# Routed experts of a graph and mixture-of-experts kernel: one tile after another, or down products of one tile between up products of the next

## The chip, the core and the metric

The kernel runs on one core of a Trainium2 chip. The core has TensorE (PE: matmuls; PEld: its weight loads), VectorE (DVE), ScalarE (ACT), GpSimd (POOL), and SyncE (SP), which issues transfers. Each engine runs its own instructions in order; between engines only semaphores set an order. The metric is the device time of one execution in microseconds (us); the median of several runs counts.

## The reference

The first half is a layer of a graph network; the second half, which the change is about, is a mixture of experts on its 3125 rows of 256 features, `x`:

```python
xn = layernorm(x)
shared = gelu(xn @ W1s + b1s) @ W2s + b2s           # W1s 256x1024, W2s 1024x256
rw = softmax(xn @ Wr)                               # 8 experts
topw, topi = top_k(rw, 2); topw = topw / sum(topw)
mask = sum(one_hot(topi, 8) * topw[..., None], -2)
h = gelu(einsum('bsd,edf->bsef', xn, W1p) + b1p)    # expert e: 256x1024
priv = einsum('bsef,efd->bsed', h, W2p) + b2p       # expert e: 1024x256
out = x + shared + einsum('bsed,bse->bsd', priv, mask)
```

The kernel computes `priv` only for the two experts that a row chooses.

## The kernel before

The kernel runs five blocks one after another: nodes, edges, update, shared expert, routed experts. The change touches the last one, `routed_block`, alone. There, rows are sorted by expert in DRAM (`slots_d`, each row with its number and its gate), in tiles of 256 rows (`TOK`); an expert has at least three tiles, and these inputs make 29 in all. Tile counts are read at run time (`counts_i`).

Every float32 product is made of three products of float32r halves: a matrix is split into `hi`, its rounded copy, and `lo`, the rest. The hidden layer has eight slices (`FC`) of 128 features. For each tile:

- SP loads its rows into the single buffer `rows` (`x_slot_tile` in the trace; line 1679), once `meta_done` says that the buffer may be overwritten.
- PE turns the rows (`turn`, line 1837, four transposes into `q_psX`), ACT copies them to `xf` (line 1735), DVE splits them into `xhi` (1768) and `xlo` (1770).
- PE makes all eight up products (line 1259, six matmuls each, 48 in all, into four buffers `q_psA`); ACT applies Gelu to each (1729); DVE casts to `hhi` (1777) and subtracts to `hlo` (1781).
- PE makes all eight down products (line 1266, six matmuls each, into `q_psB`); between the fourth and the fifth it turns the next tile's rows.
- DVE splits the next tile's columns (`split_x`), and then adds the bias (1800), applies the gate (1803) and puts the result into `ob`, one buffer for each half of a tile. It waits for `ob_free` first.
- POOL adds each half to the output rows by an indirect DMA (1705) and waits until it has landed (1709) before it starts the next half and sets `ob_free`.

During the first two tiles of an expert ACT and DVE also split the next expert's weights in eight pieces (`whi` 1751, `wlo` 1818), four pieces in each tile. When the last piece is done, SP loads the weights of the expert after that into `raw` (two transfers of 1 MB, line 1225 and the one after it); SP then goes on with the rows of the expert's further tiles, on the same queue. Experts run as a loop over pairs with the last two behind it; tiles from the third on run in a loop of their own (`further`).

Of the kernel before, what the change touches and what calls it, by code (L numbers as in the profile page):

```python
# [1591 lines left out]
def routed_block(nc, v):  # L1592
# [4 lines left out]
    with ExitStack() as ctx:  # L1597
# [10 lines left out]
        meta = sb("q_meta", [P, SUB, 2], I32)  # L1608
        index = [sb(f"q_index{m}", [P, 1], I32) for m in range(SUB)]
        xf = sb("q_xf", [P, KC, TOK])  # L1610
        xhi = sb("q_xhi", [P, KC, TOK], F32R)
        xlo = sb("q_xlo", [P, KC, TOK], F32R)
# [3 lines left out]
        b1_st = sb("q_b1", [P, FC])  # L1616
        b2_st = sb("q_b2", [P, FEAT])
# [3 lines left out]
        psB = [pb(f"q_psB{i}") for i in range(SUB)]  # L1621
# [3 lines left out]
        rows_in, added, w_go = v["slot_in"], sem("q_added"), sem("q_w_go")  # L1625
        add_go, ob_free, b1_done, b2_done = sem("q_add_go"), sem("q_ob_free"), sem("q_b1_done"), sem("q_b2_done")
        turned, xf_done = sem("q_turned"), sem("q_xf_done")
        begun = sem("q_begun")
# [4 lines left out]

        def experts(eng, expert):

            def one(e, h):
                n = eng.value_load(counts_i[0:1, at(e)], min_val=LEAST, max_val=TILES)  # L1640
                first = eng.value_load(counts_i[0:1, at(e + EXPERTS)], min_val=0, max_val=TILES - LEAST)  # L1641
                expert(e, h, n, first)

            with eng.Fori(0, EXPERTS // 2 - 1) as pair:
                one(pair * 2, 0)
                one(pair * 2 + 1, 1)
            one(EXPERTS - 2, 0)
            one(EXPERTS - 1, 1)

        def further(eng, n, first, tile):  # L1650

            with eng.Fori(2, n) as i:
                tile(nc.s_assert_within(first + i, 0, TILES - 1, skip_runtime_bounds_check_because=
                                        "the experts' tiles add up to TILES at most"))

        def second(first):
            return nc.s_assert_within(first + 1, 0, TILES - 1, skip_runtime_bounds_check_because=
                                      "every expert has its first two tiles")

        def splits_next(e):  # L1660

            return not (isinstance(e, int) and e == EXPERTS - 1)

        def piece(w, n):
            width = (KC * HID + FC * FEAT) // PIECES
            return w[:, n * width:(n + 1) * width]
# [5 lines left out]
        @block.sync  # L1672
        def _(sp):
            def load_rows(s):

                first_row = sp.snap((s + 1) * TOK)

                sp.wait_ge(meta_done, s + 1)
                sp.dma_start(rows[:], slots_d[at(first_row, TOK), :].rearrange("(m p) f -> p m f", p=P)
                             ).then_inc(rows_in, 16)  # L1680

            def expert(e, h, n, first):
                load_rows(first)
                load_rows(second(first))
                if not isinstance(e, int):
# [6 lines left out]
            experts(sp, expert)  # L1692

        @block.gpsimd
        def _(pool):
            pool.sem_inc(ob_free, SUB)
# [3 lines left out]
            def tile(s):  # L1700
                for m in range(SUB):
                    pool.wait_ge(ob_done, s * SUB + m + 1 + SUB)
# [8 lines left out]
            def expert(e, h, n, first):  # L1711
                tile(first)
                tile(second(first))
                further(pool, n, first, tile)

            experts(pool, expert)

        @block.scalar
        def _(act):
            act.sem_inc(gelu_done, 4)  # L1720
            act.wait_ge(turned, 1)
            nc.scalar.activation(xf[:].rearrange("p k n -> p (k n)"), psX[:], ACT.Copy).then_inc(xf_done, 1)

            def tile(s, after=None, pieces=0):
                for f in range(FC):
# [3 lines left out]
                    nc.scalar.activation(hf[f][:], psA[f % 4][:, 0:TOK], ACT.Gelu, bias=b1_st[:, f:f + 1]  # L1729
                                         ).then_inc(gelu_done, 1)  # L1730
                    if after is not None and f % 2 == 1:
                        after(pieces + f // 2)
                act.wait_ge(turned, s + 2)
                act.wait_ge(xlo_done, s + 1)
                nc.scalar.activation(xf[:].rearrange("p k n -> p (k n)"), psX[:], ACT.Copy).then_inc(xf_done, 1)

            def expert(e, h, n, first):

                act.wait_ge(gelu_done, first * FC + 4)
                nc.scalar.activation(b1_st[:], b1_sb[:, at(e + 1), :].rearrange("p o f -> p (o f)"), ACT.Copy  # L1740
                                     ).then_inc(b1_done, 1)
                act.wait_ge(b1_done, e + 1)

                def split(f):

                    if f == 0:

                        act.wait_ge(down_done, first * SUB + SUB)

                        act.wait_ge(w_in, e * 32 + 32 * 3)  # L1750
                    nc.scalar.activation(piece(whi[h], f), piece(raw, f), ACT.Copy).then_inc(whi_done, 1)

                tile(first, split if splits_next(e) else None, 0)
                tile(second(first), split if splits_next(e) else None, PIECES // 2)
                act.sem_inc(begun, 1)
                further(act, n, first, tile)

            experts(act, expert)

        @block.vector  # L1760
        def _(dve):
            dve.sem_inc(hlo_done, FC)
            dve.sem_inc(ob_done, SUB)

            def split_x(s):

                dve.wait_ge(xf_done, s + 1)
                nc.vector.tensor_copy(xhi[:], xf[:]).then_inc(xhi_done, 1)
                dve.wait_ge(xhi_done, s + 1)
                nc.vector.tensor_tensor(xlo[:], xf[:], xhi[:].bitcast(F32), ALU.subtract).then_inc(xlo_done, 1)  # L1770

            split_x(0)
            nc.vector.tensor_copy(meta[:], rows[:, :, FEAT:ROW].bitcast(I32)).then_inc(meta_done, 1)

# [9 lines left out]
            def tile(s, after=None, pieces=0):  # L1784
                dve.wait_ge(down_done, s * SUB + SUB)
                high(s, 0)
                for f in range(FC):
# [3 lines left out]
                    if after is not None and f % 2 == 1:  # L1791
                        after(pieces + f // 2)

                split_x(s + 1)

                dve.wait_ge(ob_free, s * SUB + SUB)
                for m in range(SUB):
                    dve.wait_ge(down_done, s * SUB + m + 1 + SUB)
                    nc.vector.tensor_copy(index[m][:], meta[:, m, 0:1])  # L1799
                    nc.vector.tensor_tensor(biased[:, m, :], psB[m][:, 0:FEAT], b2_st[:], ALU.add  # L1800
                                            ).then_inc(biased_done, 1)
                    dve.wait_ge(biased_done, s * SUB + m + 1)
                    nc.vector.tensor_scalar(ob[m][:], biased[:, m, :], meta[:, m, 1:2].bitcast(F32), None, ALU.mult  # L1803
                                            ).then_inc(ob_done, 1)
                dve.wait_ge(ob_done, s * SUB + SUB + SUB)
# [117 lines left out]
```

## Time and profile before

| | us |
|---|---|
| median of 3 runs (lowest, highest) | 1535.57 (1532.69, 1537.29) |
| the profiled execution | 1527.47 |
| its span, first to last instruction | 1525.5 |
| PE's part of the routed stage in it | 1119.4 to 1510.4 |

In the rows below, times are us from the start of the span unless they are marked ns. Busy time is the time in which an engine executes; an engine that waits for a semaphore is idle. The profile names who ended each wait. A matmul lasts longer than the distance to the next one, because matmuls overlap. The granted clock (PEclk) is a share of full speed: 1.00 is 2.4 GHz, 0.50 is 1.2 GHz.

### The profile page before, as it was taken

Reading aid. Unit: us, or ns where it says so; the run is one execution under the profiler, and the core shown is the slowest. Engines: PE = TensorE matmul, PEld = TensorE weight load, DVE = VectorE, ACT = ScalarE, POOL = GpSimd, SP = SyncE. Lnnn points to the kernel's source line nnn. Section 1 sums busy time; section 2 is a strip of 40 time slices with the busy share of each in tenths; the row PEclk is TensorE's granted clock in tenths of the full one; section 3 lists DMA queues with packets and bytes.
Section 4 is the critical chain, followed back from the end, with each engine's and each line's share of the span. In section 5 each row is a group of like instructions: output and inputs, shape, how many; then the busy total and the mean of one; then the engine's idle time right before and its main releaser. Section 6 shows DMA issues by size and latency. Waiting matters only on the chain. (4 is left out here: it accounts for less than half of the span.)

```text
span 1525.5 us, 30800 instructions
## 1 busy us (share of the span) xinstructions
PE 1242.2 (81%) x8929; PEld 1036.3 (68%) x8930; DVE 781.7 (51%) x1903; ACT 721.1 (47%) x2362; POOL 577.6 (38%) x595
## 2 busy tenths in 40 slices
PE   4638888788887878876789788979889989798996
PEld 3416566565665656655557566968889889798995
DVE  6504445444445344435357476623356657566764
ACT  4605556455556455546458357433333344343432
POOL 3354554554454545554541000363212324233322
PEclk9758878787888777889979897988999999899998
DMA  4332332333232333333333447454333433333222
GB/s 147 103 94 80 100 86 82 84 93 83 79 100 76 96 79 86 89 87 84 91 80 110 128 174 239 134 182 152 128 95 93 98 77 70 74 88 93 43 46 35
DMA packets 118076, 150.92 MB, mean 99 GB/s; under 512 B 29502, under 2 KB 97246, under 8 KB 117888
## 3 DMA queue, kind: packets, MB, share of 16 engines
q0 software_dynamic: 29568, 65.62, 17.8%
q1 hardware_dynamic: 84528, 81.22, 17.4%
q10 hardware_dynamic: 3920, 3.41, 0.7%
q8 instruction: 22, 0.36, 0.1%
q14 instruction: 38, 0.31, 0.1%
HBM read 104.55 MB, written 45.63 MB: 98 GB/s over the span
## 5 line engine op out<-in xcount | busy, mean ns | idle before, releaser
L706 PE MATMUL psY<-prod,hots 128*64 128x128 f32 x2352 | 382.1, 321 | 67.4 <-issue 66.1
L706 PEld LDWEIGHTS psY<-prod,hots 128*64 128x64 f32 x2352 | 326.0, 164 | 104.0 <-issue 103.8
L563 ACT ACTIVATE hots<-hot,sh_st 128x64 f32<-128x64 f32 x1568 | 384.8, 334 | 0.2 <-issue 0.2
L702 PE MATMUL psY<-prod,hots 128*64 128x256 f32 x784 | 285.5, 477 | 40.5 <-issue 29.1
L538 POOL DMA_INDIRECT x_wlo<-h_tab,src_sb x224 | 215.3, 961 | 210.4 <-DVE prod L610 142.9
L621 DVE SCALAR_TENSOR_TENSOR y_sb<-psY,mask,y_sb 128x256 f32 x196 | 85.7, 479 | 384.7 <-remote 357.6
L1705 POOL DMA_INDIRECT out_rows<-q_ob,q_index x58 | 123.3, 2125 | 310.3 <-DVE q_ob L1803 208.5
L538 POOL DMA_INDIRECT rows<-h_tab,src_sb x168 | 161.1, 959 | 164.3 <-DVE prod L610 115.7
L552 ACT ACTIVATE hid<-psE 128x256 f32<-128x256 f32 x98 | 37.1, 379 | 364.0 <-remote 320.2
L690 PE MATMUL psW<-fc_w,hid 64*128 64x256 f32 x784 | 143.7, 447 | 37.1 <-issue 36.7
L1729 ACT ACTIVATE q_hf<-q_psA,q_b 128x256 f32<-128x256 f32 x232 | 109.7, 473 | 109.5 <-PE q_psA L1259 106.2
L1266 PE MATMUL q_psB<-x_whi,q_hhi 128*128 128x256 f32 x464 | 140.0, 302 | 25.9 <-DVE q_hlo L1781 25.9
L702 PEld LDWEIGHTS psY<-prod,hots 128*64 128x64 f32 x784 | 96.4, 157 | 91.4 <-issue 80.9
L690 PEld LDWEIGHTS psW<-fc_w,hid 64*128 64x128 f32 x784 | 80.8, 207 | 90.6 <-issue 77.1
L1266 PE MATMUL q_psB<-x_whi,q_hlo 128*128 128x256 f32 x464 | 135.5, 292 | 0.0
L1266 PE MATMUL q_psB<-x_wlo,q_hhi 128*128 128x256 f32 x464 | 135.4, 292 | 0.0
L1259 PE MATMUL q_psA<-q_xhi,x_whi 128*128 128x256 f32 x464 | 132.3, 285 | 3.4 <-DVE q_xlo L1770 2.6
L1259 PE MATMUL q_psA<-q_xlo,x_whi 128*128 128x256 f32 x464 | 131.0, 282 | 0.0
L1259 PE MATMUL q_psA<-q_xhi,x_wlo 128*128 128x256 f32 x464 | 130.8, 282 | 0.0
L1266 PEld LDWEIGHTS q_psB<-x_whi,q_hhi 128*128 128x128 f32 x464 | 92.4, 199 | 28.6 <-issue 27.9
L681 PE MATMUL psE<-e_st,w 16*128 16x256 f32 x196 | 79.0, 484 | 28.2 <-DMA e_st<-in_ele_t 22.6
L1781 DVE TENSOR_TENSOR q_hlo<-q_hf,q_hhi 128x256 fp32r<-128x256 f32 x232 | 94.1, 416 | 0.0
(209 smaller groups left out, 2267.7 us busy)
## 6 DMA issues: line engine op xcount, KB each, us to landing
x_raw<-in_w SPq DMA_DIRECT2D x18, 1024.0 KB
slots_d<-blank SPq DMA_DIRECT2D x49, 258.0 KB
x_slot_tile<-slots_d SPq DMA_DIRECT2D x30, 258.0 KB, 2.7
s_row<-xn_d SPq DMA_DIRECT2D x50, 128.0 KB
x_wlo<-h_tab,src_sb POOLq DMA_INDIRECT x224
x_sb<-in_x SPq DMA_DIRECT2D x5, 640.0 KB, 5.9
h_tab<-x_sb ACTq DMA_DIRECT2D x5, 640.0 KB, 3.3
u_x<-in_x SPq DMA_DIRECT2D x5, 640.0 KB, 7.2
```

Of the source, the lines that this page charges most:

```text
L538: pool.indirect_dma_start(out=rows[t % RING][:, c, :, :].rearrange("p a u -> p (a u)"), out_offset=None, in_=h_tab, in_offset=bass.Indirec ...
L563: ins = nc.scalar.activation(hots[p][:, c, n, :], hot[p][:, c, :], ACT.Copy, scale=sh_st[p][:, 4 * c + n:4 * c + n + 1])
L621: ins = nc.vector.scalar_tensor_tensor(out=acc, in0=psY[p][:, 0:FEAT], scalar=mask[:, half, at(j)], in1=acc, op0=ALU.mult, op1=ALU.add)
L681: nc.tensor.matmul(psE[p][:, 0:PART], w0[:], e_st[p][:], start=True, stop=True).then_inc(hid_done, 1)
L690: ins = nc.tensor.matmul(psW[p][:, c, :, :], hid[p][part, P * (c % 2):P * (c % 2) + P], fc_w[part, :, :], start=True, stop=True)
L702: nc.tensor.matmul(psY[p][0:SPAN, 0:FEAT], hots[p][:, c, 0, :], prod[p][:, c, 0:4, :].rearrange("p a u -> p (a u)"), start=(c == 0), stop= ...
L706: ins = nc.tensor.matmul(side[:, k::3 - k, :][:, 0:2, :], hots[p][:, c, k + 1, :], prod[p][:, c, 4::k + 1, :][:, 0:2, :], start=(c == 0 an ...
L1259: ins = nc.tensor.matmul(ps, w1_part(w, k, f), x(k), start=(n == 0), stop=(n == len(terms) - 1))
L1266: ins = nc.tensor.matmul(ps, h, w2_part(w, f), start=(f == 0 and n == 0), stop=(f == FC - 1 and n == 2))
L1705: pool.indirect_dma_start(out=out, out_offset=bass.IndirectOffsetOnAxis(ap=index[m][:], axis=0), in_=ob[m][:], in_offset=None, compute_op= ...
L1729: nc.scalar.activation(hf[f][:], psA[f % 4][:, 0:TOK], ACT.Gelu, bias=b1_st[:, f:f + 1]).then_inc(gelu_done, 1)
L1781: nc.vector.tensor_tensor(hlo[:, f, :], hf[f][:], hhi[:, f, :].bitcast(F32), ALU.subtract).then_inc(hlo_done, 1)
```

## The change

Only `routed_block` changes. What it does:

- **PE.** `tile(s)` now goes through eight slots. In slot f it makes down product f of the tile before (`down`) and then up product f of tile s. After the third up product it turns the rows of tile s+1. After the last tile the eight down products of that tile stand alone.
- **DVE.** `output` of a tile (bias, gate, `ob`) runs two tiles later, after the second `lo` of that tile. `split_x(s+1)` runs after the sixth `lo` of tile s, and copies the rows' numbers and gates to a ring of four `meta` buffers, which frees `rows`.
- **Buffers.** `xhi`, `xlo` and `q_psB` have two sides, chosen by the tile's number at run time. `ob` is still one buffer for each half.
- **Weights.** The eight pieces are split one after each slice of an expert's second tile.
- **Experts** are written out one after another, with constant indices; staged copies of the biases (`q_b1`, `q_b2`) are gone.

```diff
-            def load_rows(s):
-                first_row = sp.snap((s + 1) * TOK)
-                sp.wait_ge(meta_done, s + 1)
...
+            def load_next(s):
+                row = sp.snap((s + 1) * TOK)
+                sp.wait_ge(meta_done, s + 1 + 2)
+                sp.dma_start(rows[:], slots_d[at(row, TOK), :].rearrange("(m p) f -> p m f", p=P)).then_inc(rows_in, 16)
+
+            for e in range(EXPERTS):
+                n, first = extent(sp, e)
+                load_next(first)
+                load_next(within(first + 1))
+                if e + 3 <= EXPERTS:
                     sp.wait_ge(wlo_done, (e + 1) * PIECES + 2)
                     sp.sem_inc(w_go, 1)
                     load_weights(sp, raw, w1, w2, e + 3, w_in)
-                further(sp, n, first, load_rows)
+                further(sp, n, first, load_next)
...
+            def output(ahead, e):
+                side = dve.snap(ahead % 2)
+                slot = dve.snap((ahead + 2) % 4)
+                dve.wait_ge(meta_done, ahead + 1)
+                dve.wait_ge(ob_free, ahead * SUB + SUB)
+                dve.wait_ge(down_done, ahead + 1)
+                for m in range(SUB):
+                    nc.vector.tensor_copy(index[m][:], meta[:, at(slot), m, 0:1].rearrange("p o c -> p (o c)"))
+                    nc.vector.tensor_tensor(biased[:, m, :], psB[:, at(side), m, :].rearrange("p o f -> p (o f)"),
+                                            b2_sb[:, e + 1, :], ALU.add).then_inc(biased_done, 1)
+                for m in range(SUB):
+                    dve.wait_ge(biased_done, ahead * SUB + m + 1)
+                    nc.vector.tensor_scalar(ob[m][:], biased[:, m, :],
+                                            meta[:, at(slot), m, 1:2].rearrange("p o c -> p (o c)").bitcast(F32),
+                                            None, ALU.mult).then_inc(ob_done, 1)
+
+            def tile(s, e, done=None, after=None):
                 high(s, 0)
                 for f in range(FC):
                     if f + 1 < FC:
                         high(s, f + 1)
                     low(s, f)
-                    if after is not None and f % 2 == 1:
-                        after(pieces + f // 2)
-                split_x(s + 1)
...
+                    if f == 1 and done is not None:
+                        output(*done)
+                    if f == 5:
+                        split_x(s + 1)
+                    if after is not None:
+                        after(f)
...
+            def down(s, e, f, side):
+                h = e % 2
+                pe.wait_ge(hlo_done, s * FC + f + 1 + FC)
+                if f == 0:
+                    pe.wait_ge(ob_done, s * SUB + SUB)
...
+            def tile(s, e, done=None):
+                h = e % 2
+                side = pe.snap(s % 2)
+                if done is not None:
+                    done_side = pe.snap(done[0] % 2)
+                for f in range(FC):
+                    if done is not None:
+                        down(*done, f, done_side)
+                    if f == 0:
+                        pe.wait_ge(xlo_done, s + 2)
+                    pe.wait_ge(gelu_done, s * FC + f + 1)
+                    up_product(nc, psA[f % 4][:, 0:TOK], whi[1 - h], wlo[1 - h],
...
+                    if f == 2:
+                        turn(s + 1)
```

How the instructions stand at three places, as compiled. First SP's queue at the end of an expert's second tile, before: the weights (`x_raw`), then the rows of the tile after the third.

```order
L1679 ISA [waits q_meta_done]
L1679 DMA x_slot_tile<-slots_d 128x2x258
L1687 ISA
L1225 ISA [waits wlo_done]
L1225 DMA x_raw<-in_w 128x2x1024
L1227 DMA x_raw<-in_w 128x8x256
L1652 UNCONDITIONAL_BRANCH
L1652 ISA
L1679 ISA [waits q_meta_done]
L1679 DMA x_slot_tile<-slots_d 128x2x258
```

SP's queue at the same place in the changed kernel:

```order
L1660 ISA [waits q_meta_done]
L1660 DMA x_slot_tile<-slots_d 128x2x258
L1225 DMA x_raw<-in_w 128x2x1024 [waits wlo_done]
L1227 DMA x_raw<-in_w 128x8x256
L1642 UNCONDITIONAL_BRANCH
L1642 ISA
L1660 ISA [waits q_meta_done]
L1660 DMA x_slot_tile<-slots_d 128x2x258
```

The order on SP is the same in both; what moved is the place on PE at which these rows are turned. PE before, where it turns the next tile's rows (`slot_in` says that they have landed): behind all up products and four of the eight down products.

```order
L1266 MATMUL q_psB<-x_whi,q_hhi 128x256
L1266 MATMUL q_psB<-x_wlo,q_hhi 128x256
L1266 MATMUL q_psB<-x_whi,q_hlo 128x256
L1859 REGISTER_ALU
L1834 ISA [waits q_xf_done,q_hlo_done]
L1837 MATMUL q_psX<-ident,x_slot_tile 128x128 [waits slot_in]
L1837 MATMUL q_psX<-ident,x_slot_tile 128x128 x3
L1266 MATMUL q_psB<-x_whi,q_hhi 128x256
L1266 MATMUL q_psB<-x_wlo,q_hhi 128x256
```

PE in the changed kernel, at the turn: the third up product ahead of it, the fourth down product (of the tile before) behind it.

```order
L1259 MATMUL q_psA<-q_xhi,x_whi 128x256
L1259 MATMUL q_psA<-q_xlo,x_whi 128x256
L1259 MATMUL q_psA<-q_xhi,x_wlo 128x256
L1827 REGISTER_ALU
L1832 MATMUL q_psX<-ident,x_slot_tile 128x128 [waits q_xlo_done,slot_in]
L1832 MATMUL q_psX<-ident,x_slot_tile 128x128 x3
L1839 REGISTER_ALU
L1845 MATMUL q_psB<-x_whi,q_hhi 128x256 [waits q_hlo_done]
L1845 MATMUL q_psB<-x_wlo,q_hhi 128x256
```

The turn moved from the middle of the down products to the third of eight slots. DVE before, at the end of a tile in the loop: the columns are split behind the last `hlo`, while PE makes down products.

```order
L1777 CAST q_hhi<-q_hf 128x256 [waits q_gelu_done]
L1781 TENSOR_TENSOR q_hlo<-q_hf,q_hhi 128x256 [waits q_hhi_done] x2
L1767 REGISTER_ALU
L1768 CAST q_xhi<-q_xf 128x512 [waits q_xf_done]
L1770 TENSOR_TENSOR q_xlo<-q_xf,q_xhi 128x512 [waits q_xhi_done]
L1798 REGISTER_ALU [waits q_ob_free]
L1799 COPY q_index<-q_meta 128x1 [waits q_down_done]
```

DVE in the changed kernel, from the seventh cast of a tile (its Gelu is the one of the seventh up product) to the tile's end:

```order
L1766 CAST q_hhi<-q_hf 128x256 [waits q_gelu_done]
L1770 TENSOR_TENSOR q_hlo<-q_hf,q_hhi 128x256 [waits q_hhi_done]
L1754 ISA [waits q_xf_done]
L1754 COPY q_xhi<-q_xf 128x512
L1756 ISA
L1756 COPY q_meta<-x_slot_tile 128x4
L1760 REGISTER_ALU [waits q_xhi_done]
L1760 TENSOR_TENSOR q_xlo<-q_xf,q_xhi 128x512
L1765 REGISTER_ALU
L1766 CAST q_hhi<-q_hf 128x256 [waits q_gelu_done]
L1770 TENSOR_TENSOR q_hlo<-q_hf,q_hhi 128x256 [waits q_hhi_done] x2
```

The split of the columns moved ahead of the last two slices and stands behind a cast that waits for the seventh Gelu.

## Rows read from the trace of the kernel before

**Rows 1.** Windows: stretch, length, busy us (instructions) of PE to POOL, PEclk, DMA, GB/s

```profile
1119.40:1510.40 391.00, 363.33 (x2900) 357.55 (x2900) 251.48 (x784) 153.47 (x324) 120.15 (x56) 0.96 0.34 75
1393.40:1399.00 5.60, 5.57 (x26) 5.57 (x27) 3.46 (x13) 0.00 (x0) 1.65 (x1) 0.50 0.38 70
1463.00:1510.00 47.00, 47.00 (x399) 47.00 (x399) 30.88 (x101) 17.56 (x36) 13.76 (x8) 1.00 0.28 46
```

**Rows 2.** Chain of waits, a late tile: start us, us, what, count

```profile
1474.93 5.63 PE q_psA L1259 x48
1480.56 2.88 PE q_psB L1266 x24
1483.44 0.44 PE q_psX L1837 x4
...
1486.75 5.63 PE q_psA L1259 x48
```

**Rows 3.** Tile view of out_rows, 1100 to 1526: durations ns min/median/max; landing us

```profile
L1705 POOL DMA_INDIRECT out_rows<-q_ob,q_index x58: 1549/1550/5923, 1134.3 to 1516.4; - x58
...
DMA to landing us min/median/max: 3.7/4.1/10.3
```

**Rows 4.** Waits in 1115 to 1525: who waited for whom, us in total, times, longest

```profile
DVE q_index L1799 <- POOLq L1709: 62.1, 18, 7.7
...
PE q_psB L1266 <- DVE q_hlo L1781: 25.9, 9, 5.0
```

**Rows 5.** Chain of waits behind one stall of PE

```profile
1393.43 5.49 PE q_psB L1266 x24
```

**Rows 6.** Timeline of SP at the start of the routed stage: start us, issue us

```profile
1114.28 0.38 SPq L1225 DMA_DIRECT2D x_raw<-in_w  x1
...
1115.22 0.58 SPq L1344 DMA_DIRECT2D out_rows<-s_ob  x1
1119.56 0.40 SPq L1679 DMA_DIRECT2D x_slot_tile<-slots_d  x1
```

**Rows 7.** Tile view of x_slot_tile, 1118 to 1524: its 29 loads

```profile
DMA to landing us min/median/max: 2.6/2.8/6.2
```

**Rows 8.** Timeline of SP at a later load of weights

```profile
1142.04 0.37 SPq L1225 DMA_DIRECT2D x_raw<-in_w  x1
```

**Rows 9.** DMA engines from 1142 to 1152: busy tenths in 40 slices

```profile
DMA  0000990589999999979999999999999920000000
```

**Rows 10.** Groups of instructions, 1100 to 1525: busy us, mean ns; idle before

```profile
L1818 DVE TENSOR_TENSOR x_wlo<-x_raw,x_whi 128x512 fp32r<-128x512 f32 x56 | 38.4, 685 | 0.0
```

**Rows 11.** Timeline of PE, ACT and DVE: an up product's last matmul, what follows

```profile
1501.82 0.28 PE L1259 MATMUL q_psA<-q_xhi,x_wlo 128*128 128x256 f32 x1
...
1502.14 0.47 ACT L1729 ACTIVATE q_hf<-q_psA,q_b 128x256 f32<-128x256 f32 x1 [0.23 <-PE q_psA L1259]
...
1502.65 0.30 DVE L1777 CAST q_hhi<-q_hf 128x256 fp32r<-128x256 f32 x1
1502.85 0.42 DVE L1781 TENSOR_TENSOR q_hlo<-q_hf,q_hhi 128x256 fp32r<-128x256 f32 x1
```

**Rows 12.** Chain of waits at the start of the stage

```profile
1118.14 0.44 DVE q_xhi L1768
...
1118.61 0.70 DVE q_xlo L1770
...
1119.43 7.34 PE q_psA L1259 x48
```

**Rows 13.** Chain of waits at the end of the program

```profile
1511.78 3.71 DMA out_rows<-q_ob,q_index
...
1516.44 1.55 POOL out_rows L1705
```

**Rows 14.** Timeline of POOL and DVE: an add beside the split of weights

```profile
1178.79 5.74 POOL L1705 DMA_INDIRECT out_rows<-q_ob,q_index  x1 [3.55 <-DMA out_rows<-q_ob,q_index]
...
1183.14 0.69 DVE L1770 TENSOR_TENSOR q_xlo<-q_xf,q_xhi 128x512 fp32r<-128x512 f32 x1
```

More of the change, by code:

```diff
@@ L1632, in routed_block, with within, extent @@
         block = ctx.enter_context(nc.Block())
[L1637 to L1648, printed above, removed]
+        def within(value):
+            return nc.s_assert_within(value, 0, TILES - 1, skip_runtime_bounds_check_because=
+                                      "the experts' tiles add up to TILES at most")
+        def extent(eng, e):
+            n = eng.value_load(counts_i[0:1, e:e + 1], min_val=LEAST, max_val=TILES)
+            first = eng.value_load(counts_i[0:1, EXPERTS + e:EXPERTS + e + 1], min_val=LEAST * e, max_val=TILES - LEAST)
+            return n, first
         def further(eng, n, first, tile):
             with eng.Fori(2, n) as i:
[L1653 to L1662, printed above, removed]
+                tile(within(first + i))
         def piece(w, n):
-            width = (KC * HID + FC * FEAT) // PIECES
+            width = WW // PIECES
             return w[:, n * width:(n + 1) * width]
@@ L1709, in tile @@
                     pool.sem_inc(ob_free, 1)
-            def expert(e, h, n, first):
+            for e in range(EXPERTS):
+                n, first = extent(pool, e)
                 tile(first)
-                tile(second(first))
+                tile(within(first + 1))
                 further(pool, n, first, tile)
-            experts(pool, expert)
         @block.scalar
@@ L1817, in split @@
+                    if f == 5:
+                        split_x(s + 1)
+                    if after is not None:
+                        after(f)
+            split_x(0)
+            for e in range(EXPERTS):
+                n, first = extent(dve, e)
+                def split(f, e=e):
                     dve.wait_ge(whi_done, e * PIECES + f + 1 + 2)
-                    nc.vector.tensor_tensor(piece(wlo[h], f), piece(raw, f), piece(whi[h], f).bitcast(F32),
+                    nc.vector.tensor_tensor(piece(wlo[e % 2], f), piece(raw, f), piece(whi[e % 2], f).bitcast(F32),
@@ L1826, in _ @@
-            experts(dve, expert)
+                further(dve, n, first, lambda s, e=e: tile(s, e, (s, e)))
+            output(first + n, EXPERTS - 1)
+            output(first + n + 1, EXPERTS - 1)
         @block.tensor
         def _(pe):
-            pe.sem_inc(down_done, SUB)
             def turn(s):
                 pe.wait_ge(rows_in, (s + 1) * 16)
+                pe.wait_ge(xlo_done, s + 1)
                 for k in range(KC):
@@ L1871, in _ @@
-            experts(pe, expert)
+                tile(first, e, (within(first - 1), e - 1) if e > 0 else None)
+                tile(within(first + 1), e, (first, e))
+                further(pe, n, first, lambda s, e=e: tile(s, e, (within(s - 1), e)))
+            last = within(first + n - 1)
+            side = pe.snap(last % 2)
+            for f in range(FC):
+                down(last, EXPERTS - 1, f, side)
 def kernel(**inputs):
```

151 lines of the change are left out of this document (61 added, 90 removed).

## Prediction

> **What bounds the kernel now.** I read the windows first [rows 1]. PE's part of the routed stage takes 391.0 us; PE is busy for 363.3 of them, at a mean granted clock of 0.96. In its last 47 us PE is never idle and the clock is 1.00. The chain of waits shows one tile of that stretch [rows 2]: 48 up products in 5.63 us, 24 down products in 2.88, the turn in 0.44, 24 more down products; from 1474.93 to 1486.75 that is 11.82 us. There are 58 adds, two per tile [rows 3], so 29 tiles, and 29 x 11.82 = 342.8 us is the floor. The other 48.2 us of the stage are stalls of PE and slow matmuls behind them. The waits view says who causes them [rows 4]: DVE waits 62.1 us, in 18 waits, for POOL's adds to free `ob`, and PE then waits 25.9 us, in 9 waits of up to 5.0, for the `hlo` that DVE could not make meanwhile. After one of these stalls 24 down products took 5.49 us instead of 2.88 [rows 5], at a clock of 0.50 [rows 1]. So a serial chain add, DVE, PE takes turns with a PE at its floor. At most 48 us can be won in the stage.
>
> **The change part by part.** A slot is a down product (5.76 / 8 = 0.72 us) and an up product (5.63 / 8 = 0.70): 1.42. I add to the floor what PE will wait for.
>
> *The old stalls* go: `hlo` of a tile is now wanted a whole tile after its Gelu, about 11 us, and DVE's wait for `ob_free` comes once per tile with PE a tile ahead. All 48.2 us leave the sum.
>
> *Rows behind weights.* SP still issues an expert's 2 MB of weights ahead of the rows of the tile after its third, in the same queue. At the start of the stage the trace has this case [rows 6]: rows issued at 1119.56, behind two loads and a store issued from 1114.28, landed 6.2 us later, the longest of 29 loads whose median is 2.8 [rows 7]; that is at 1125.76. The queue gave 2.1 MB + 0.66 + 0.26 in the 10.5 us from about 1115.3 (first data 1.0 after the issue), so the rows wait for what is ahead of them. A later load was issued at 1142.04 [rows 8] and keeps the DMA engines busy from 1143.0 to 1150.25 (slices 5 to 33 of 0.25 us) [rows 9]. Weights and rows, 2.36 MB, at the first rate need 8.3 us: the rows land 1.0 + 8.3 = 9.3 us after SP issues the weights.
> When is that? Let X be the end of the expert's second tile on PE. All eight pieces are split in that tile; the last one follows the last Gelu. The Gelu is done at X + 0.7, then DVE has a cast (0.2), a subtraction (0.4), a piece (0.7), a subtraction and a piece: X + 3.1 at the earliest [rows 10, 11]. DVE's work in such a tile is 8 x 1.3 us, 1.9 for the output and 1.1 for the columns, 13.4, more than PE's tile, so I put it about 1 us later: X + 4.0 with SP's wait. The rows land at X + 13.3. PE wants them after three slots, at X + 4.3, or 4.8 with the wait of the next paragraph but one: it stalls 8.5 us, in order, with everything behind it. Before, the turn stood behind all up products and half of the down products, and the weights were through by then: no wait of PE for rows is in the trace there. Six experts load weights: 6 x 8.5 = 51 us. Bounds: split done at X + 3.1 to 4.6, landing 9.0 to 10.0 later: 7.3 to 9.8 each, 44 to 59.
> The Trainium skill (DMA: Bandwidth & Descriptors, Queues, rings and completion order) says that a DMA engine takes the descriptors of one queue in ring order, which the 6.2 us bear out. It also says that completion is not first in, first out for an issuing engine; if these rows overtook the weights that way, the sum would be that of the second rival.
>
> *The first turn.* Rows of the second tile landed at 1125.76. The first tile has no down products, so they are wanted three up products after 1119.43 [rows 12], at 1121.5: 4.2 us.
>
> *A new loop.* The next tile's `xlo` now hangs on the seventh Gelu. From the end of the seventh up product (1501.94, one step of 0.12 after its last matmul) Gelu starts 0.20 later and takes 0.47, the cast starts 0.04 later, the subtraction 0.20 after it and takes 0.42 [rows 11]; then `xhi` 0.44, 0.03, `xlo` 0.70, and 0.12 until PE starts [rows 12]: 2.62 us. PE meanwhile has 0.72 + 0.70 + 0.72 = 2.14 to do. It waits 0.48 in each tile. Addresses chosen at run time add register steps of unknown length; overlap of neighbours on DVE takes up to 0.2 away. 0.3 to 0.8, taken 0.5, x 28 = 14 us (8 to 22). A tile is then 12.3 us.
>
> *Clock.* Behind a long stall PE ran slow: +2.6 us after one [rows 5, 2], +1.7 at the start (7.34 instead of 5.63) [rows 12, 2], and after short stalls nothing. Seven long stalls at 1.5: 10.5 us (0 to 18).
>
> *Adds.* A tile's two adds take 4.7 us (1511.78 to 1516.44) [rows 13] plus a landing of 4.1 [rows 3], and 1.9 for DVE's output and the wake-ups: 10.7 a tile, hidden behind 12.3. If that cover goes, see the first rival.
>
> *The end.* Before, the program ends 15.1 us after PE (PE 1510.4, span 1525.5) [rows 1]. Now the outputs of the last two tiles come after PE's work, and `ob` is still single. From the start of the last tile, the output two tiles back comes at 5.5, its adds are through at 16.2, the next at 26.9, the last at 37.6. PE is done at 12.3 + 5.8 = 18.1; so 19.5, and then the same 5.0 that follow the last landing (1516.44 + 4.1) now: 24.5. That is 9.4 more (7 to 11).
>
> *The rest* I cost at nothing: writing experts out saves DVE reloads of its loop, which ended in stalls counted above; value loads lie beside PE's queued matmuls; the staged biases (16 small copies) were off PE's path.
>
> **Sum.** 342.8 + 51 + 4.2 + 14 + 10.5 = 422.5 us against 391.0: +31.5; with the end +41. The profiled execution's 1527.47 would become 1568.4; it lay 8.1 below the median of the runs, and I add to the median: 1577 us. With all terms at their lower ends +15 (1551), at their upper ends +66 (1602).
>
> **Rivals.**
> *First: the adds become the bound (slower still).* An add that began at 1178.79 took 5.74 us instead of 1.55: DVE worked without a break until 1183.83, and the add ended 0.7 us after that [rows 14, 3]. If DVE is late after a splitting tile, it works without a break behind `output`, and the tile's first add waits for the break. With some 3.5 us more a tile takes 14.2 instead of 12.3, on the 18 or so tiles that have no stall for rows: +34, 1611 us. Against it: six of seven splitting tiles are followed by an 8.5 us stall of PE, in which POOL and DVE catch up.
> The Trainium skill (SBUF — State Buffer, on the shared port pair of DVE and GpSimd) lets the loser wait for the whole instruction of the other; held for one instruction of 0.69 us, the add would have taken some 2.3 us and this rival would cost nothing. The 5.74 us row speaks for more than one.
> *Second: rows are not held behind the weights (not slower).* If they landed 2.8 us after their issue, 0.9 behind the weights', it would be at X + 7.7: stalls of 2.9, 17 instead of 51, and 6 less for the clock: 1537, no change that can be told (about 0.3%, 4.6 us, is what a measurement of this kernel can tell). The forecast turns when stall and slow matmuls cost 3.2 us per expert instead of 10. Against it: the 6.2 us.
> *Third: faster.* If the weights were out of the queue before the rows are wanted, only the first turn, the loop and the end would stay: 361.0 + 9.4 against 391.0, -20.6, 1515. The split would have to end some 8 us earlier; its pieces are tied to the Gelus of the second tile, so I see no way.
>
> **How the numbers follow.** Forecast 0.76, first rival 0.10, second 0.08, third 0.06. The second lies on both sides of no change. Faster 0.08, same 0.05, slower 0.87. The range leaves out the two fast rivals and the end of the first: 1548 to 1612.
>
> **What would show it.** PE waiting at the turn for `x_slot_tile`: six waits of 7 to 10 us and one of 4; six row loads that take over 8 us to land; a wait of about 0.5 us for `q_xlo` in every tile; waits for `q_hlo` gone; PE's stage at about 422 us and 24 us behind it. The forecast is wrong if row loads land in 3 us, if VectorE ends the split before PE ends the tile, or if PE waits for `q_ob` all the time.

## The result, and the profile after

The changed kernel takes 1581.0 us (median of 10 runs, 1562.64 to 1584.57) against 1533.13 us of the kernel before (10 runs): a ratio of 1.0307, 95% interval 1.0267 to 1.0348. The forecast was 1577 us (1548 to 1612), slower. The profiled execution has a span of 1580.9 us.

The waits of TensorE in the changed kernel's routed stage, and the window of its part of the stage (columns as in [rows 1, 4]):

```profile
PE q_psX L1832 <- DMA x_slot_tile<-slots_d: 51.9, 7, 9.0
DVE q_index L1781 <- POOLq L1692: 23.2, 6, 6.0
...
PE q_psA L1259 <- DVE q_xlo L1760: 16.3, 29, 2.1
```

```profile
1125.80:1554.70 428.90, 362.86 (x2900) 354.96 (x2900) 248.32 (x771) 153.00 (x317) 102.63 (x54) 0.93 0.32 68
```

TensorE has the same 2900 matmuls and is busy for the same time as before [rows 1], but its part of the stage takes 429.0 us instead of 391.0. The waits for `hlo` of [rows 4] are gone, and VectorE waits 23 us for the adds instead of 62. In their place stand two waits that the kernel before did not have: for the rows at the turn (L1832) and for `q_xlo` (L1760). The tile view of `x_slot_tile` from 1140 on puts the wait for rows at 50.0 us in 6 times. This is the first of the six, in the chain of waits and on SP:

```profile
1152.28 0.69 DVE x_wlo L1811
...
1153.05 0.38 SPq L1225
...
1154.30 7.44 DMA x_slot_tile<-slots_d
...
1161.79 1.12 PE q_psX L1832 x4
1162.90 1.28 PE q_psB L1845 x6
```

```profile
1153.05 0.38 SPq L1225 DMA_DIRECT2D x_raw<-in_w  x1
1153.48 0.46 SPq L1227 DMA_DIRECT2D x_raw<-in_w  x1
1154.30 0.38 SPq L1660 DMA_DIRECT2D x_slot_tile<-slots_d  x1
```

VectorE ends the last piece, SP issues the weights and then the rows, the rows arrive 8.7 us after the weights' issue, and TensorE, which wanted them at 1154.40, turns them at 1161.79. The work behind the wait is slow: six matmuls in 1.28 us instead of 0.72. The window 1161.8 to 1165.2 has a granted clock of 0.56:

```profile
1161.80:1165.20 3.40, 3.40 (x18) 3.40 (x19) 0.00 (x0) 0.00 (x0) 1.58 (x1) 0.56 0.01 1
```

An ordinary tile, in the chain of waits (start, us, what):

```profile
1475.59 0.97 PE q_psA L1259 x6
...
1485.56 0.48 ACT q_hf L1716
...
1486.07 0.13 DVE q_hhi L1766
...
1486.69 0.34 DVE q_xhi L1754
1487.03 0.08 DVE q_meta L1756
...
1487.15 0.70 DVE q_xlo L1760
1487.86 0.28 issue
1488.13 0.97 PE q_psA L1259 x6
1489.10 0.72 PE q_psB L1845 x6
```

From the seventh Gelu on the path runs over ACT and DVE and back to TensorE. From one first up product to the next it is 1475.59 to 1488.13, 12.54 us, against 11.82 of matmuls. The first matmul behind the wait, on PE's timeline:

```profile
1488.13 0.38 PE L1259 MATMUL q_psA<-q_xhi,x_whi 128*128 x1 [0.48 <-DVE q_xlo L1760]
```

The adds, by the tile view of `out_rows`, and the end of the program in the chain of waits:

```profile
L1688 POOL DMA_INDIRECT out_rows<-q_ob,q_index x58: 1550/1552/4912, 1157.6 to 1571.8; - x58
...
DMA to landing us min/median/max: 3.7/3.9/8.3
```

```profile
1556.25 3.79 DMA out_rows<-q_ob,q_index
...
1571.81 1.55 POOL out_rows L1688
```

TensorE ends at 1554.73; four more adds follow, one after another, and the span ends 26.2 us behind TensorE (15.1 before).

Where the time went, in the two profiled executions:

| | forecast | measured |
|---|---|---|
| six stalls for rows, with the slow matmuls behind | 60 (51 + 6 x 1.5) | 62.0 (waits 50.0) |
| first tile: turn and slow matmuls | 5.7 (4.2 + 1.5) | 5.4 |
| loop over `xlo` | 14 (0.5 x 28) | 19 (0.72 in each of 27 tiles) |
| TensorE's part of the stage | 422.5 | 429.0 (391.0 before) |
| behind TensorE | 24.5 | 26.2 (15.1 before) |

The six tiles with a stall last 21.6 to 23.4 us from first up product to first up product; less 12.54 each they give 9.0, 10.5, 10.7, 10.9, 10.7 and 10.2, together 62.0. The first tile takes 12.24 us instead of 6.79 (5.63 + 0.44 + one down product of 0.72). Outside the change the two executions differ by 6.3 us: the first up product begins at 1125.78 instead of 1119.43 [rows 12].

### The profile page after: what moved, and what is told of

Same layout as the page of the kernel before. It is cut to its first block and busy times, and to the rows that moved or that the text cites. A ratio compares the mean times of both kernels' runs of the same rounds, so it can differ in the third digit from the quotient of the medians.

```text
span 1580.9 us, 30993 instructions
## 1 busy us (share of the span) xinstructions
PE 1247.2 (79%) x8929; PEld 1037.9 (66%) x8929; DVE 779.4 (49%) x1895; ACT 720.5 (46%) x2353; POOL 564.6 (36%) x594
## 5 line engine op out<-in xcount | busy, mean ns | idle before, releaser
L706 PE MATMUL psY<-prod,hots 128*64 128x128 f32 x2352 | 388.9, 322 | 82.2 <-issue 81.0
L702 PE MATMUL psY<-prod,hots 128*64 128x256 f32 x784 | 287.9, 481 | 42.6 <-issue 33.6
L1688 POOL DMA_INDIRECT out_rows<-q_ob,q_index x58 | 108.8, 1876 | 373.6 <-DVE q_ob L1786 276.9
L1716 ACT ACTIVATE q_hf<-q_psA,x_b 128x256 f32<-128x256 f32 x232 | 110.3, 476 | 272.5 <-PE q_psA L1259 272.4
L1259 PE MATMUL q_psA<-q_xhi,x_whi 128*128 x464 | 135.7, 292 | 16.3 <-DVE q_xlo L1760 16.3
L1766 DVE CAST q_hhi<-q_hf 128x256 fp32r<-128x256 f32 x232 | 71.6, 309 | 155.1 <-ACT q_hf L1716 154.7
L1845 PE MATMUL q_psB<-x_whi,q_hhi 128*128 128x256 f32 x464 | 135.7, 293 | 0.0
L1259 PE MATMUL q_psA<-q_xlo,x_whi 128*128 x464 | 132.6, 286 | 0.0
L1259 PE MATMUL q_psA<-q_xhi,x_wlo 128*128 x464 | 132.2, 285 | 0.0
L1259 PEld LDWEIGHTS q_psA<-q_xhi,x_whi 128*128 128x128 f32 x464 | 90.4, 195 | 22.1 <-issue 22.1
```

The lines of the kernel that those rows point to most:

```text
L702: nc.tensor.matmul(psY[p][0:SPAN, 0:FEAT], hots[p][:, c, 0, :], prod[p][:, c, 0:4, :].rearrange("p a u -> p (a u)"), start=(c == 0), stop= ...
L706: ins = nc.tensor.matmul(side[:, k::3 - k, :][:, 0:2, :], hots[p][:, c, k + 1, :], prod[p][:, c, 4::k + 1, :][:, 0:2, :], start=(c == 0 an ...
L1259: ins = nc.tensor.matmul(ps, w1_part(w, k, f), x(k), start=(n == 0), stop=(n == len(terms) - 1))
L1688: pool.indirect_dma_start(out=out, out_offset=bass.IndirectOffsetOnAxis(ap=index[m][:], axis=0), in_=ob[m][:], in_offset=None, compute_op= ...
L1766: nc.vector.tensor_copy(hhi[:, f, :], hf[f][:]).then_inc(hhi_done, 1)
L1845: ins = nc.tensor.matmul(psB[:, at(side), m, :].rearrange("p o f -> p (o f)"), a[:, f, P * m:P * m + P], w2_part(w, f), start=(f == 0 and ...
```

## The experiments

The theory: the rows that stand behind 2 MB of weights cost 62 us, the loop over `xlo` about 19, and the adds are hidden. The rival that mattered is the prediction's first: the adds are the next bound. Below, "part" is TensorE's part of the routed stage (first up product to last matmul), "end" what follows it, both in the one profiled execution of each run; ratios are against the kernel before on the same chip. The first tile alone, whose matmuls begin slow, lasts 11.6 to 15.2 us in these executions, so 2 or 3 us of difference between two parts show nothing.

| run | part | end | ratio (95% interval) |
|---|---|---|---|
| before | 391.0 | 15.1 | 1 |
| changed | 429.0 | 26.2 | 1.0307 (1.0267 to 1.0348) |
| rows ahead | 403.5 | 25.5 | 1.0134 (1.0075 to 1.0193) |
| columns split early | 413.8 | 29.6 | 1.0249 (1.0194 to 1.0303) |
| both | 389.4 | 30.8 | 1.0041 (1.0004 to 1.0078) |
| rows on another queue | 431.7 | 25.8 | 1.0288 (1.0224 to 1.0353) |
| rows between the weights | 415.6 | 26.0 | 1.0224 (1.0178 to 1.0269) |
| both, no adds | 348.7 | 2.4 | 0.9598 (0.9557 to 0.9638) |
| both, output in halves | 346.8 | 23.1 | 0.9749 (0.9716 to 0.9782) |
| before, wait by halves | 383.2 | 15.0 | 0.9951 (0.9893 to 1.0008) |
| changed, output in halves | 433.4 | 23.4 | 1.0319 (1.0243 to 1.0395) |
| halves and early split, rows behind | 413.6 | 24.2 | 1.0234 (1.0152 to 1.0315) |
| halves and rows ahead, split late | 371.4 | 23.7 | 0.9918 (0.9879 to 0.9956) |

**Rows ahead of the weights.**

```diff
...
-                load_next(first)
-                load_next(within(first + 1))
...
-                    load_weights(sp, raw, w1, w2, e + 3, w_in)
-                further(sp, n, first, load_next)
+            for s in range(3):
+                load_next(s)
...
+                load_weights(sp, raw, w1, w2, e + 3, w_in)
+                with sp.Fori(0, n) as i:
+                    load_next(within(first + i + 3))
...
```

> The changed kernel, with one thing moved on SP: the rows of the tile after an expert's third are issued ahead of the next weights instead of behind them (the same transfers, the same queue). Theory (rows wait behind 2 MB of weights): the six waits of TensorE at the turn, 7.4 to 9.0 us each, go, and with them the slow matmuls behind them: the six tiles with a stall lasted 62 us longer than their neighbours together. 1581 - 62 = 1519 us, which is 0.99 of the kernel before; no wait for x_slot_tile over 1 us after the first tile. Rival (the adds become the bound once PE no longer waits, the prediction's first rival): some 18 tiles at 14.2 instead of 12.5 us, 1519 + 31 = 1550 us, with waits of VectorE for q_ob and of TensorE for q_hlo. Rival (the rows are late because the stage before or DVE frees their buffer late): the six waits stay, 1581.

The six stalls are gone, but only 25.5 of the 62 us are won. The waits of this run:

```profile
DVE q_index L1784 <- POOLq L1695: 47.3, 14, 6.9
...
PE q_psA L1259 <- DVE q_xlo L1763: 34.8, 28, 4.8
...
PE q_psX L1835 <- DMA x_slot_tile<-slots_d: 1.8, 1, 1.8
```

and its chain of waits in a tile that splits weights and the one after it:

```profile
1246.20 7.12 DMA out_rows<-q_ob,q_index
...
1254.27 7.74 DMA out_rows<-q_ob,q_index
...
1264.33 5.72 DMA out_rows<-q_ob,q_index
```

TensorE waits for rows once, at the start. VectorE's wait for the adds has doubled, from 23 to 47 us, and the wait for `q_xlo`, which stands behind it on VectorE, from 16 to 35. At this place the adds themselves are the longest chain. So the rival holds: a ratio of 1.0134 is 1554 us on the scale of 1533, and the rival said 1550.

**Columns split a slice earlier.**

```diff
-                    if f == 5:
+                    if f == 4:
                         split_x(s + 1)
```

> The changed kernel, with one thing moved on VectorE: the next tile's columns are split after the fifth slice instead of the sixth, so that xlo no longer hangs on the seventh Gelu. Theory (a loop Gelu, cast, subtraction, xhi, xlo, first up product sets the tile's period): the waits of TensorE for q_xlo go, and with them 0.72 us in each of 27 tiles (a tile without a stall takes 12.54 us from its first up product to the next tile's, against 11.82 us of matmuls), 19 us; TensorE then comes to the turn 0.7 us earlier and waits there so much longer, six times, 4 us. 1581 - 19 + 4 = 1566 us. Rival (the 0.72 us are the price of the alternating order itself): the waits for q_xlo go, but tiles still take 12.5 us, 1581.

```profile
PE q_psX L1832 <- DMA x_slot_tile<-slots_d: 54.3, 7, 9.1
...
PE q_psA L1259 <- DVE q_xlo L1760: 4.2, 6, 2.1
```

The waits for `q_xlo` are gone but for the start and the last tiles, and undisturbed tiles take 11.7 to 12.0 us (turn to turn) instead of 12.5; the last five, in which such waits remain, 12.2 to 12.5. The alternating order itself costs nothing. TensorE's part is 15.2 us shorter (19 - 4 = 15 expected), and the end 3.4 longer, since the adds did not become faster.

**Both.** The two edits above together.

> Both moves of the two runs before together. If the two causes are all that keeps TensorE from its floor, their gains add up, without the 4 us that the stalls took back: 1581 - 62 - 19 = 1500 us, 0.978 of the kernel before, and a tile takes 11.8 to 12.0 us. Rival (the adds become the bound): an output and its two adds take 10.7 us when VectorE leaves gaps, and an add took 4.9 us in eight-slice stretches without a gap, so some 18 tiles at 14 us: 1500 + 40 = 1540 us, with waits for q_ob.

```profile
DVE q_index L1784 <- POOLq L1695: 63.3, 21, 8.1
```

The rival again: TensorE's part is 389.4 us, hardly better than in the kernel before, and the ratio of 1.0041 is 1539 us on the scale of 1533, where the rival said 1540. VectorE waits 63 us for the adds, as much as before the change [rows 4]. This is one of the long pieces, in the chain of waits, with SP's issues beside it:

```profile
1186.55 7.12 DMA out_rows<-q_ob,q_index
...
1194.62 8.19 DMA out_rows<-q_ob,q_index
...
1202.89 0.13 DVEq L1784
...
1207.63 1.64 PE q_psA L1259 x6
```

```profile
1194.48 0.38 SPq L1225 DMA_DIRECT2D x_raw<-in_w  x1
1194.91 0.95 SPq L1227 DMA_DIRECT2D x_raw<-in_w  x1
```

A tile's two adds took 16.3 us here, more than a tile: the first was slow on POOL (4.65 us), the second was issued in the same moment as 2 MB of weights and landed 8.19 us later. VectorE stood before `ob_free` meanwhile, and TensorE got neither `ob_done` nor `xlo`. The slow add on POOL, and what VectorE did beside it:

```profile
1186.55 4.65 POOL L1691 DMA_INDIRECT out_rows<-q_ob,q_index  x1 [4.96 <-DVE q_ob L1789]
```

```profile
1189.67 0.17 DVE L1759 COPY q_meta<-x_slot_tile 128x4 int32 x1
1189.88 0.69 DVE L1763 TENSOR_TENSOR q_xlo<-q_xf,q_xhi 128x512 f32 x1
```

VectorE's only pause beside this add is the 0.04 us ahead of 1189.88, and the add ends 1.32 us after it. All 17 adds of this run that took over 2.2 us ended 1.30 to 1.32 us after VectorE's first pause, of 0.04 or 0.05 us.

**Rows on another queue.** ScalarE issues the rows of the tile after an expert's third, behind a semaphore that SP sets after issuing the weights.

```diff
...
+                if e + 3 <= EXPERTS:
+                    act.wait_ge(w_go, e + 1)
+                    act.wait_ge(meta_done, first + 5)
+                    act.dma_start(rows[:], slots_d[at(act.snap((first + 3) * TOK), TOK), :].rearrange(
+                        "(m p) f -> p m f", p=P)).then_inc(rows_in, 16)
```

> The changed kernel, with the rows of the tile after an expert's third issued by ScalarE on its own queue, as soon as SP has issued the two transfers of weights: the same moment as in the changed kernel, another queue. Theory (the order within SP's queue holds them): they land 3 to 4 us after their issue, beside the weights, and TensorE waits some 3 us at the turn instead of 8.3: 1581 - 6 x 5.4 = 1549 us. Rival (not the queue's order: the weights keep the DMA engines busy, and rows that move meanwhile are as late in any queue): rows land 7 to 9 us after their issue, 1575 to 1581 us.

```profile
1145.10 7.30 DMA x_slot_tile<-slots_d
...
1152.44 1.11 PE q_psX L1840 x4
```

The rows, issued 1.2 us after the weights, still take 7.3 us here, and 7.3 to 8.4 in the six cases. The DMA view of this run by queue (packets, MB, share of 16 engines), first from 1145.1 to 1148.6, then from 1148.6 to 1152.1; q1 is SP's queue, q10 ScalarE's:

```profile
q1 hardware_dynamic: 385, 1.14, 86.3%
```

```profile
q1 hardware_dynamic: 919, 0.93, 79.0%
q10 hardware_dynamic: 272, 0.26, 23.0%
```

In the first stretch SP's queue moved the first transfer of weights and ScalarE's queue nothing; in the second both moved together, and the rows ended with the weights. In all six cases the rows' first data came 3.7 to 4.0 us after their issue. The order within SP's queue is therefore not what holds the rows. The rival is right: the weights keep the engines, whichever queue the rows are in. The six tiles with a stall are together only 0.6 us shorter than in the changed kernel; that TensorE's part is longer (431.7 us) comes from the first tile, 15.2 us instead of 12.2.

**Rows between the two transfers of weights.**

```diff
                 sp.dma_start(raw[:, 0:KC * HID] ... w1 ...).then_inc(w_in, 16)
+                load_next(within(first + 2))
                 sp.dma_start(raw[:, KC * HID:] ... w2 ...).then_inc(w_in, 16)
```

> The changed kernel, with one thing moved on SP: the rows of the tile after an expert's third are issued between the two 1 MB transfers of weights, on the same queue. This halves what is ahead of them. Theory (the rows come when the data issued before them has been moved): the first transfer lands 5.0 us after its issue, the rows 1.0 to 1.5 later, so 6.3 us after the weights' issue instead of 9.6 (mean of six); the six waits at the turn shrink from 8.3 to about 5.0 us, 6 x 3.3 = 20 us, 1561 us, and up to half of it is given back by the adds, as in the run with the rows ahead of all weights (33 us of 62): 1561 to 1571. Rival (the rows are late for another reason, and the run with the rows ahead only gained because they were issued 4 us earlier): waits of 8 us, 1581.

```profile
1171.33 0.38 SPq L1668
...
1171.98 5.18 DMA x_slot_tile<-slots_d
...
1177.21 1.11 PE q_psX L1839 x4
```

With half of the bytes ahead the rows came 5.8 us after the weights' issue, and the six waits are 4.6 to 6.7 us, 5.4 on average (5.0 expected). The wait follows the bytes issued ahead. TensorE's part is 13.4 us shorter, less than 6 x 3.0: a stall cost 2.4 us beyond its wait instead of 2.0, and the first tile took 13.6 us instead of 12.2. That the adds took some back, as expected, is not shown: VectorE waited 25.7 us for them, against 23.2.

**Both, without adds.** The two moves again; the kernel leaves out the 58 adds.

```diff
-                    pool.indirect_dma_start(
-                        out=out, out_offset=bass.IndirectOffsetOnAxis(ap=index[m][:], axis=0),
-                        in_=ob[m][:], in_offset=None, compute_op=ALU.add).then_inc(added, 16)
-                    pool.wait_ge(added, (s * SUB + m + 1) * 16)
```

> Both moves (rows ahead of the weights, columns split a slice earlier), and the 58 indirect transfers that add the routed experts' results to the output left out: the results are computed, put into ob and dropped. It shows what the adds cost. Theory (with the stalls for rows gone the chain of add, landing, add, VectorE's wait for ob sets the pace): TensorE's part falls from 389 us to 343 to 352 (29 tiles at 11.82 to 12.0, and 4 at the start), the 31 us behind it to about 6: 1535 - 41 - 25 = 1469 us (1463 to 1478). Rival (VectorE's own work in the tiles that split weights, 13.4 us by the prediction against 11.8, or the clock is what is left): TensorE's part stays over 365 us, 1485 us or more.

```profile
1146.40:1495.10 348.70, 345.72 (x2900) 344.61 (x2900) 243.31 (x775) 152.97 (x317) 0.00 (x0) 0.98 0.21 64
```

The part falls to 348.7 us, 5.9 above the floor of 342.8: the first tile takes 14.4 us instead of 6.8, and the tiles behind it 11.76 on average, a little less than 11.82. On the scale of 1533 us the ratio is 1471, as expected. Neither VectorE's work in the tiles that split weights nor the clock is left as a bound. What lay between 389.4 and 348.7 us was the adds.

**Both, and the output in halves.**

```diff
-                dve.wait_ge(ob_free, ahead * SUB + SUB)
                 dve.wait_ge(down_done, ahead + 1)
-                for m in range(SUB):
+                for m in halves:
+                    dve.wait_ge(ob_free, ahead * SUB + m + 1)
...
-                    if f == 1 and done is not None:
-                        output(*done)
+                    if f in (1, 3) and done is not None:
+                        output(*done, [f // 2])
...
```

> Both moves, and the output of a tile in two: VectorE waits for ob_free of one half at a time, makes the first half of the output behind the second slice and the second half behind the fourth. The two halves' buffers now stand in for each other: one is filled while the other is being added. Theory (the chain of VectorE's wait, output and two adds in series sets the pace): the chain loses VectorE's 1.9 us and the wait of the first half for the second, 9.3 us a tile when adds are undisturbed; two tiles around a load of weights need 7.1 + 8.3 + 5.4 + 3.8 = 24.6 us of adds against 23.7 of matmuls. TensorE's part falls from 389 to 350 to 365 us, 1496 to 1511 us, 0.98 to 0.99 of the kernel before. Rival (the adds alone, slowed by VectorE's unbroken work and by the weights, are longer than the tiles): 1525 to 1535.

The window of TensorE's part, and the adds in the tile view:

```profile
1143.10:1490.00 346.90, 344.20 (x2900) 342.62 (x2900) 252.74 (x775) 152.80 (x317) 87.99 (x55) 0.99 0.39 85
```

```profile
L1691 POOL DMA_INDIRECT out_rows<-q_ob,q_index x58: 1549/1549/2027, 1173.5 to 1504.0; - x58
...
DMA to landing us min/median/max: 3.6/3.8/7.1
```

All adds are still there, and TensorE is as fast as without them. This version beats both kernels: 1514.62 us against 1551.26 in the same runs, a ratio of 0.9749. It did better than expected (350 to 365 us), and the expectation had not counted that the adds themselves became faster: none takes over 2.03 us on POOL, where 17 of 58 took more than 2.2 in the run with both. Two adds in flight at once, which might shorten the end, were not tried.

**The kernel before, waiting by halves.** The same wait in `before`, at its old place.

> The kernel before, with one thing changed: VectorE waits for ob_free of one half at a time, and so fills the first half of ob while the second half of the tile before is still being added. It asks whether the gain of the run with halves needs the interleaved products. Theory (it does): VectorE still stands at the end of each tile until the second add of the tile before has landed, and with it the next tile's hlo; the chain of adds loses at most VectorE's 1.9 us in the 9 tiles in which TensorE waited, and some of the slow matmuls behind; 0 to 20 us of the 48 us that lie above the floor of 342.8, a ratio of 0.987 to 1.0. Rival (the wait for both halves was the whole trouble before, too): TensorE's part falls from 391 to under 355 us, a ratio under 0.98.

```profile
DVE q_index L1799 <- POOLq L1709: 42.8, 16, 6.6
...
PE q_psB L1266 <- DVE q_hlo L1781: 21.5, 8, 4.0
```

7.8 us are won of the 48 above the floor, and the interval reaches 1.0008. The wait by halves alone is not the gain. In the old order VectorE's `hlo` is still wanted at once.

**The changed kernel with the output in halves alone.**

> The changed kernel, with the output in halves alone: the rows stay behind the weights and the columns are split after the sixth slice. It asks what the chain of adds costs while the other two causes stand. Theory (the adds are hidden behind the stalls and the loop): TensorE's part stays at 425 to 431 us, and only the end gains about 3 us (26.2 to 23.1); ratio 1.026 to 1.031. Rival (the adds and the other two causes add up, 40 us as between the run with both moves and the one with halves): 1550 us, ratio 1.005 to 1.01.

No gain: the part is 433.4 us, a little more than expected (1.8 us of it in the first tile), the end 23.4. VectorE waits 1.8 us for the adds instead of 23, and TensorE gains nothing by it. In the changed kernel the adds are hidden, as the prediction had them.

**The best version with one of its three edits undone.** First the rows behind the weights again:

> The run with halves (rows ahead, columns split early, output in halves), with the first of the three undone: the rows stand behind the weights again. Theory (with adds and loop out of the way the six stalls cost all that the prediction gave them, 10 us each, since nothing is hidden behind them any more): TensorE's part rises from 346.8 to 407 to 413 us, ratio 0.975 + 0.041 = 1.016. Rival (the stalls never cost more than the 33 us that their removal gained in the changed kernel): 380 us, ratio 0.996.

```profile
PE q_psX L1834 <- DMA x_slot_tile<-slots_d: 55.3, 7, 9.9
```

The part rises by 66.8 us (60 to 66 expected), 1.5 of it in the first tile. Then the columns split late again:

> The run with halves, with the second of the three undone: the columns are split after the sixth slice again. Theory (the loop costs 0.72 us in each of 27 tiles, whatever else is there): TensorE's part rises from 346.8 to 365 to 368 us, ratio 0.975 + 0.013 = 0.988. Rival (with no stall in which DVE and POOL catch up, VectorE falls behind in the tiles that split weights and the loop costs more): 375 us or more, ratio 0.993.

The part rises by 24.6 us, between theory and rival: ordinary tiles take the 12.5 us of the changed kernel, six of the seven tiles that split weights 12.9 to 13.4, and the first tile 1.7 us more than in the best version.

So each cause has two prices. Taken away alone from the changed kernel, the rows give 25.5 us of TensorE's part, the loop 15.2, the output in halves nothing. Brought back alone into the best version they cost 66.8, 24.6 and, by the run with both, 42.6.

## Why the prediction was right

- **The time.** The forecast of 1577 us looks closer to the 1581.0 than its working was: about 41 us of difference were forecast and 47.9 measured, and the base of the forecast, the median of three runs, lay 2.4 us above that of ten.
- **The old stalls go.** Right: no wait for `q_hlo` is left in the changed kernel.
- **Rows behind weights.** Right: 50.0 us of waits against 51, 8.3 each against 8.5. Measured from X, which is 1149.21 for the first of the six (one step of 0.12 after the last up matmul of the expert's second tile), the split ended at X + 3.8 to 4.1, 3.9 on average, forecast 4.0. The rows landed 8.7 to 10.2 us after the weights' issue, 9.6 on average instead of 9.3 (the forecast's own rate gives 8.2 us for the 2.36 MB, not 8.3), and TensorE wanted them at X + 5.2 instead of 4.8. The reason was too narrow. The 6.2 us row [rows 6, 7] shows rows behind weights in one queue, and the step concluded that the queue's order holds them; the run with ScalarE's queue gives almost the same lateness without that order, and the run with 1 MB ahead shows that bytes ahead are what counts. The Trainium skill (DMA: Bandwidth & Descriptors, Queues, rings and completion order) speaks of ring order for the descriptors of one queue. This case shows that a second queue is no way around it while a large transfer is on.
- **The first turn.** The total was right by luck: 5.4 us against 4.2 of wait and 1.5 of slow matmuls. The wait was 1.9 us, and slow matmuls made the rest (granted clock 0.50 in 1125.8 to 1130.0): the three up products ahead of the turn took 4.2 us instead of 2.1, and so the rows were wanted later.
- **The new loop.** The wait was right: 0.48 us in an ordinary tile, as forecast, and 14.2 us in all behind the first tile's start. The term was undersized by what a wait costs beyond itself. Matmuls of 0.28 us that start 0.12 apart overlap; behind the wait that overlap is lost, and the first matmul lasts 0.38. So the wait of 0.48 costs 0.72, and the term came to 19.4 us (0.72 x 27) instead of 14. That is most of the 6.5 us by which the forecast of TensorE's part fell short (422.5 against 429.0); most of the rest lies in the six stalls, 62.0 us instead of 60.
- **Clock.** 62.0 - 50.0 = 12 us behind six stalls, 2.0 each, of which some 0.24 is the lost overlap; 1.5 was taken.
- **Adds.** Right that they are hidden. 5 of 58 took over 2.2 us on POOL, and VectorE waited for them 23 us that cost TensorE nothing, as the changed kernel with the output in halves shows.
- **The end.** From the last tile's start, its first down product at 1536.7, the adds were through at 17.2, 28.1 and 38.9 us, forecast 16.2, 26.9 and 37.6. The output two tiles back came at 6.3 instead of 5.5, behind the wait for `xlo`, which makes about half of the 1.7 us by which the end was longer than forecast.
- **The first rival** (adds) did not come here, but it was next in line: it decided the run with the rows ahead and the run with both. The sentence against it, that POOL and VectorE catch up in the stalls, is what these runs bear out. The slowest adds lasted 5.79 and 4.66 us in them, far more than one instruction of VectorE (0.69) would explain, as the row of 5.74 had said [rows 14]. The forecast read VectorE's work beside that add as unbroken until 1183.83; there is a pause of 0.03 us ahead of 1183.14, and the add ended 1.39 us after it.
- **The second rival** would not have come with another queue either.
- **The third rival** saw no way to have the rows before the weights. Issuing them first is one, but its price left out the adds: TensorE's part was 403.5 us instead of 361.0, and 371.4 with the output in halves as well.

## What to carry to other kernels

When two chains run beside each other, taking away the longer one pays only down to the shorter; price a stall by bringing it back into a version that has no other, not only by removing it. Before rows or columns are wanted earlier, look at which transfer stands ahead of them in time, in any queue, and issue the small one first. Where an engine waits for two buffers that are freed one after the other, wait for each by itself, and put the work on each at its own place.

## What the runs showed of the hardware

- A load of 258 KB issued 1.2 us after 2 MB moved nothing for 3.5 us on its own queue and then shared the engines: 7.3 us to landing. An add on POOL's queue issued with 2 MB of weights took 8.19 us to land, where 3.8 is the median of the run with halves. The three queues drew on one set of 16 engines.
- A wait of 0.48 us cost TensorE 0.72 at a granted clock of 1.00: the rest is the overlap of matmuls (0.28 us long, 0.12 apart) that is lost behind it.
- All 17 slow adds of the run with both, up to 4.66 us on POOL, ended 1.30 to 1.32 us after VectorE's first pause beside them, and a pause of 0.04 us was enough. In the run with halves adds took 1.76 and 2.03 us beside VectorE work without any pause. What makes an add wait for a pause is thus not settled by VectorE's lack of breaks alone; it stays open.
